# Other places in the step for a comparison, two low parts and the counting of rows in an attention and mixture-of-experts kernel

**Profiler page.** One profiled execution on the slowest core, in us unless ns is written; L12 is line 12 of the kernel. 1 busy time (PEld: TensorE's weight loads), 2 busy tenths in 40 slices (PEclk: granted clock), 3 DMA queues, 4 the chain that ended last, 5 costly groups with the idle time before them and its releaser, 6 DMA issues. The chain is left out here.

```text
span 1106.1 us, 27931 instructions
## 1 busy us (share of the span) xinstructions
PE 841.5 (76%) x8966; PEld 673.3 (61%) x9061; DVE 793.0 (72%) x2041; ACT 656.9 (59%) x1589; POOL 698.3 (63%) x775
## 2 busy tenths in 40 slices
PE   2577888888888888888888888790499999999200
PEld 1355666656666666666666666560399999999200
DVE  4597999999999999999999999654222222222385
ACT  2346566656566666656566566450577777777376
POOL 5554476667666666766666676244187777778575
PEclk9589999999999999999999999995699999999655
DMA  1554466446545654564555455303833323321365
GB/s 56 113 107 88 85 124 119 99 100 123 115 99 109 122 118 93 124 123 97 114 125 111 93 121 119 89 27 113 194 102 83 84 79 83 85 79 52 117 197 164
DMA packets 143100, 117.39 MB, mean 106 GB/s; under 512 B 15104, under 2 KB 136208, under 8 KB 142960
## 3 DMA queue, kind: packets, MB, share of 16 engines
q1 hardware_dynamic: 131856, 94.46, 39.4%
q0 software_dynamic: 8640, 17.97, 5.6%
q10 hardware_dynamic: 2464, 3.18, 1.1%
HBM read 28.03 MB, written 24.31 MB: 47 GB/s over the span
## 5 line engine op out<-in xcount | busy, mean ns | idle before, releaser
L524 ACT ACTIVATE p<-ps_exp 128x512 f32<-128x512 f32 x384 | 229.6, 599 | 254.3 <-PE ps_exp L967 199.6
L393 POOL TENSOR_TENSOR rope_sum<-rope_cos,rope_sin 128x512 f32<-128x512 f32 x128 | 162.3, 1269 | 84.9 <-DVE rope_sin L687 80.1
L651 DVE TENSOR_REDUCE row_max<-ps_max 128x2 f32<-128x512 f32 x256 | 173.5, 680 | 31.0 <-PE ps_max L944 30.7
L1247 POOL DMA_INDIRECT y_dram<-ys,dest x142 | 137.8, 970 | 48.6 <-issue 46.8
L1406 DVE SCALAR_TENSOR_TENSOR dest<-xs,expert_no 128x2 int32<-128x2 f32 x71 | 31.5, 444 | 174.6 <-PE ps_y L1482 173.6
L431 POOL DMA_INDIRECT xs_dram<-x_all,row_no x128 | 134.3, 1049 | 32.5 <-issue 31.2
L942 PE MATMUL ps_max<-k_stack,q_stack 120*128 120x256 f16 x512 | 100.8, 278 | 61.2 <-DVE row_max L654 29.8
L1482 PE MATMUL ps_y<-w_sb,hid 128*128 x1136 | 139.8, 277 | 4.3 <-DMA w_sb<-w 3.1
L1482 PEld LDWEIGHTS ps_y<-w_sb,hid 128*128 128x128 f32 x1136 | 133.7, 193 | 5.6 <-issue 4.8
L1302 ACT ACTIVATE hid<-ps_h,b_sb 128x256 f32<-128x256 f32 x284 | 111.5, 476 | 12.9 <-PE ps_h L1471 12.7
L965 PE MATMUL ps_exp<-q_stack,k_stack 121*128 121x256 f16 x512 | 98.5, 273 | 4.2 <-DMA q_stack<-neg_maxT 0.4
(11 more groups left out here) (190 smaller groups left out, 2079.5 us busy)
## 6 DMA issues: line engine op xcount, KB each, us to landing
k_stack<-parts SPq DMA_DIRECT2D x192, 128.0 KB
q_stack<-parts SPq DMA_DIRECT2D x192, 128.0 KB
xs<-xs_dram SPq DMA_DIRECT2D x71, 132.0 KB, 2.3
y<-y_dram SPq DMA_DIRECT2D x16, 512.0 KB, 4.1
k_stack<-parts SPq DMA_DIRECT2D x96, 64.0 KB
q_stack<-parts SPq DMA_DIRECT2D x96, 64.0 KB
x_in<-x SPq DMA_DIRECT2D x32, 128.0 KB, 4.1
out<-zo SPq DMA_DIRECT2D x16, 256.0 KB, 2.4
```

Of the source, the lines that this page charges most:

```text
L393: g.tensor_tensor(rope_sum[:, s], rope_cos[:, s], rope_sin[:, s], ALU.add if s else ALU.subtract).then_inc(sum_done, 1)
L524: a.activation(dst, ps_exp[:, u % 2], ACT.Exp, scale=SCALE).then_inc(exp_done, 1)
L651: v.tensor_reduce(row_max[:, b.par, 1, h:h + 2], ps_max[:, u % 2].rearrange("p (h t) -> p h t", h=2), AX.X, ALU.max).then_inc(max_done, 1)
L1247: g.indirect_dma_start(out=y_dram, out_offset=bass.IndirectOffsetOnAxis(ap=dest[:, b.slot, r:r + 1], axis=0), in_=ys[:, b.slot, r], in_off ...
```

**Old kernel.**

| what | value |
|---|---|
| median of three runs | 1108.64 us |
| the profiled execution's own time | 1107.9 us |
| its span | 1106.1 us |
| mean granted clock of TensorE | 0.927 |
| TensorE (PE) busy | 841.5 us, 76% |
| VectorE (DVE) busy | 793.0 us, 72% |
| GpSimd (POOL) busy | 698.3 us, 63% |
| ScalarE (ACT) busy | 656.9 us, 59% |

**Reference program.**

```python
x = layernorm(x + attention(x))          # 32 sequences, 256 rows, 128 wide; 16 heads of 8 + 32 rotated
x = layernorm(x + experts(x))            # 8 experts, each row goes to its best 2

# attention, for each sequence
q_rope, k_rope = apply_rope(q_rope, cos, sin), apply_rope(k_rope, cos, sin)
q, k = concatenate([q_content, q_rope]), concatenate([k_content, k_rope])
attn = softmax(where(causal, q @ k.T * scale, -inf))
x1 = layernorm(x + (attn @ v) @ W_o)

# experts, for each row
probs = softmax(x1 @ gate_w.T)
top_w, top_i = top_k(probs, 2)
out = sum over the 2 of top_w * (gelu(x1 @ w1[e] + b1[e]) @ w2[e] + b2[e])
```

**Patch.** In the step of VectorE, `picks`, `keep_expert` and `members` go from sub-step 5 to 7, `place_of`, `picked_of` and `row_no_of` from 8, 9, 10 to 9, 10, 11 (the first of them now behind `norm`), `q_lo(b, 0)` from 11 to 10, ahead of the last rotation, and `q_lo(b, 1)` from 2 to 1, ahead of `resid_of` and the first rotation. On TensorE, `counts_of` goes from sub-step 7 to 8, behind `o_of`.

```diff
@@ step of VectorE
                         if s == 9 and (b := at(-1)):
                             norm(b)
-                        if s == 8 and (b := at(-2)):
+                        if s == 9 and (b := at(-2)):
                             place_of(b)
-                        if s == 9 and (b := at(-2)):
+                        if s == 10 and (b := at(-2)):
                             picked_of(b)
-                        if s == 10 and (b := at(-2)):
+                        if s == 11 and (b := at(-2)):
                             row_no_of(b)
                         if s == 0 and (b := at(3)):
                             split_q(b)
                         if s == 1 and (b := at(3)):
                             split_kv(b)
+                        if s == 1 and (b := at(2)):
+                            q_lo(b, 1)
                         if s == 1 and (b := at(-2)):
                             resid_of(b)
...
-                        if s == 5 and (b := at(-2)):
+                        if s == 7 and (b := at(-2)):
                             picks(b)
                             keep_expert(b)
                             members(b)
-                        if s == 11 and (b := at(3)):
+                        if s == 10 and (b := at(3)):
                             q_lo(b, 0)
-                        if s == 2 and (b := at(2)):
-                            q_lo(b, 1)
@@ step of TensorE
                         if s == 8 and (b := at(-1)):
                             o_of(b)
-                        if s == 7 and (b := at(-2)):
+                        if s == 8 and (b := at(-2)):
                             counts_of(b, at)
```

**After the run.** New time over old: 1.0228, so slower.

The changed kernel takes 1134.49 us (median of four runs, 1134.1 to 1138.54) against 1110.81 us of the kernel before in the same session: a ratio of 1.0228, 95% interval 1.018 to 1.0276. It is slower by 24 us.

The account below looks back on a forecast made before the run. The prediction took the round through the stack transfers, about 21.2 us, as the floor. Two new waits, together about 0.6 us with 0.4 lasting in some 30 steps, gave 1108.6 + 12 = 1121 us, range 1094 to 1140.

Parts of the forecast that it names:

- The floor: Attention loop: round from stack transfers' issues through landing and TensorE's next four sub-steps, again about 21.2 us, nothing shortened.
- the rival of a shorter step, 1090 us: Freed 2.6 us makes both waits vanish, transfers issue sooner, step falls 0.6 us; faster by over 1%: chance 0.18.
- The comparison gives back 1.4 us a step, each low part 0.6 us: VectorE, attention loop: operations placed where GpSimd should interfere less, freeing 2.6 us of VectorE in all.
- The values' matmul comes some 0.2 us later: TensorE: addition to next_row comes about 1.4 us later, VectorE about 1.2 us sooner, so some 0.2 us later.
- The low part waits for the high part: VectorE, ahead of last rotation: waits for ScalarE's high part, delaying TensorE's next rotation from 415.23 to 415.63, 0.4 us.
- Of 0.6 us together, 0.4 should last: Both new waits together about 0.6 us, of which 0.4 expected to last in each step.
- The loss was counted in the steps of the loop alone: Forecast loss: 0.4 us in each of some 30 steps, 12 us added to 1108.6.

**Why the prediction had the direction right and half of the loss.**

**The main cause.** The low part of the first two query groups was put ahead of the last rotation, and there VectorE has to wait for ScalarE's high part: 1.2 us a step, during which the rotation behind it waits too, and with it TensorE's next rotation, 0.53 us a step where it waited for nothing before. With that one operation put back behind the rotation and the rest of the change kept, the kernel took 1109.5 us against 1107.7 us before the change (ratio 1.0009, interval 0.9986 to 1.0032), where the whole change has 1.0228. Moved alone on the kernel before, that operation cost half as much (1120.6 us, ratio 1.0118): the other half needs the rest of the change beside it. With the order kept and only the high part made one sub-step earlier, so that the wait is gone, the mean step fell from 22.41 to 21.71 us (21.64 before the change) and the kernel took 1114.2 us (1107.5 before), 2.1 us of what was left being in the fill. So in the loop the wait is the cost, not the operation's own time. (That edit also takes the high part out from behind ScalarE's copy of the values, so it cuts the round described next in two places at once.)

**How the second wait adds to it.** The values' matmul now stands 1.4 us a step for the addition to next_row, which comes behind the normalisation. ScalarE's copy of the values waits 1.1 us a step for this matmul, and the high part comes behind that copy: with the counting chain put back, the copy's wait is gone and the low part's wait falls from 1.2 to 0.5 us. So in the changed kernel the two waits stand on one round: the maximum of sub-step 9, normalisation, addition, values' matmul, the scores of sub-step 10, ScalarE's exponential, copy and high part, VectorE's low part, last rotation, TensorE's next rotation. With the low part ahead of the rotation, cutting the matmul's wait to 0.7 us, by making the additions ahead of the normalisation, brought the step to 21.67 us. With the low part back behind the rotation the matmul's wait is unchanged, 20.1 us in fourteen steps, and the kernel is as fast as before; it is not shown whether the wait is free there or paid for by the VectorE time that the rest of the change frees. The second is possible, as the counting chain moved alone, with both low parts left in place, did cost 0.75%.

**What holds the step at 21.6 us.** Four kernels (the one before, the one with the low part back, the one with the high part earlier and the one with the additions first) share a step of 21.62 to 21.71 us, though VectorE's busy time in their 26 steps is 546, 505, 505 and 505 us. Single executions of one kernel differ by more than that (the kernel before took 1100.7 to 1112.7 us in its last sixteen), so the order among the four means nothing. There is a floor, and it is not VectorE's work. That it is the round through the stack transfers stays argued: TensorE waits for them in ten, seven, eight and thirteen of fourteen steps of these four, and in eleven of fourteen in two kernels with a longer step (21.88 and 21.99 us), so how often it waits does not tell.

Point by point:

- *The floor: the freed VectorE time buys nothing, since the stack transfers' round is as long as the step.* The outcome held: VectorE's busy time fell by 1.6 us a step and no kernel was faster than the one before, so the rival of a shorter step, 1090 us, fell too. The reason given is not shown.
- *The comparison gives back 1.4 us a step, each low part 0.6 us.* The comparison itself fell from 1.62 to 0.18 us and the low parts from 1.31 to 0.69 us, as forecast. But the cast behind the comparison rose from 0.15 to 0.66 us and the cast of the row numbers from 0.17 to 0.65 us, because both now meet a GpSimd operation: 1.6 us net, not 2.6. At the floor it made no difference.
- *The values' matmul comes some 0.2 us later, as the addition comes 1.4 us later and VectorE 1.2 us sooner.* This term was mis-sized, and no row shows its 1.2 us. VectorE's lead was lost before it reached the addition: the maximum of sub-step 9 waits 0.66 us for TensorE's scores. The matmul waits 1.43 us. Taking the whole chain back from the changed kernel was worth 1.0228 against 1.0134, about 10 us; the step fell by 0.42 us (22.41 - 21.99). So beside the low part's wait the term was worth at least twice what it was given. The chain moved alone cost 9 us (0.3 us a step), and together with the other low part nothing.
- *The low part waits for the high part, which delays TensorE's next rotation by 0.4 us a step.* The mechanism was right, and moved alone it is smaller than forecast: TensorE's next rotation waits 0.24 us a step and the step grows by 0.24 us (21.88 - 21.64). In the changed kernel that rotation waits 0.53 us. The arithmetic took TensorE's sub-step 10 to come when it did before; with the matmul's wait ahead of it the high part comes later, and so does all behind it.
- *Of 0.6 us together, 0.4 should last.* No row supported that discount, and the two do not shrink together, they add to each other. The step grew by 0.77 us (22.41 - 21.64), 19.8 us over 26 steps: more than the 0.3 us of the chain and the 0.24 us of the low part, each moved alone. Of the 0.77 us, 0.53 stand in the trace as the wait of TensorE's rotation; where the rest lies is open.
- *The loss was counted in the steps of the loop alone.* The fill was left out. There little overlaps, and the same order costs more. The first steps of the kernel before, and of the changed one, from 28 us (lines of VectorE, GpSimd and ScalarE):

```profile
28.95 0.68 DVE L687 TENSOR_TENSOR rope_cos<-ps_rope,tables_sb 128x512 f32<-128x512 f32 x1
29.55 0.68 DVE L687 TENSOR_TENSOR rope_sin<-ps_rope,tables_sb 128x512 f32<-128x512 f32 x1
30.63 2.48 POOL L393 TENSOR_TENSOR rope_sum<-rope_cos,rope_sin 128x512 f32<-128x512 f32 x2
...
32.59 1.08 DVE L695 TENSOR_TENSOR parts<-rope_sum,parts 128x512 f16<-128x512 f32 x1 [2.36 <-ACT parts L466]
```

```profile
30.64 1.26 POOL L393 TENSOR_TENSOR rope_sum<-rope_cos,rope_sin 128x512 f32<-128x512 f32 x1
31.93 0.63 ACT L466 ACTIVATE parts<-rope_sum 128x512 f16<-128x512 f32 x1 [1.22 <-POOL rope_sum L393]
32.59 0.69 DVE L695 TENSOR_TENSOR parts<-rope_sum,parts 128x512 f16<-128x512 f32 x1 [3.56 <-ACT parts L466]
33.20 0.68 DVE L687 TENSOR_TENSOR rope_cos<-ps_rope,tables_sb 128x512 f32<-128x512 f32 x1
33.80 0.68 DVE L687 TENSOR_TENSOR rope_sin<-ps_rope,tables_sb 128x512 f32<-128x512 f32 x1
34.56 1.26 POOL L393 TENSOR_TENSOR rope_sum<-rope_cos,rope_sin 128x512 f32<-128x512 f32 x1 [2.67 <-DVE rope_sin L687]
```

  Before, the last rotation ran at 28.95 us and GpSimd made both sums in one go; after, it waits behind the low part until 33.20 us. The low part itself comes at 32.59 us in both. The first stack transfer of the second sequence is 2.4 us late by it (46.03 against 43.65 us), and by the fifth sequence 5.7 us are lost. Every kernel with the low part ahead of the rotation and ScalarE's order as it was is 4.5 to 6.1 us late there, both with the low part behind it are 0.0 and 0.8 us late, and the one with the high part made earlier is 2.1 us late.

So 1121 us was predicted, for 12 us of loss, and 24 us came (26 between the two profiled executions: 20 in the loop, where two waits were taken as 0.4 us a step together and added 0.77, and 6 in the fill, which the sum did not have). The direction came from the right waits. The size missed by half, and the forecast lacked the two things that made the rest: that the waits add up on one round, and the fill.

**What to carry to other kernels.**

An operation moved ahead of another in one engine's list takes over the other's start: before moving it, look up when its own input ends, not only how long it takes, and whether what now stands behind it feeds another engine. In a pipeline over several engines, what a wait costs depends on what else stands on its round: here the moved counting cost nothing in one order and 10 us in another; so test moves apart and together. And count the steps in which the pipeline fills by themselves: the same order cost 0.8 us in a full step and 2.4 us in the first.

**What the runs showed of the hardware.**

- A VectorE operation that loses to GpSimd can be passed over again. In the kernel before, the comparison of 32 numbers began at 405.22 us under GpSimd's rope_sum (404.90 to 406.17 us) and ended at 406.84 us, behind x_split, GpSimd's next (406.12 to 406.79 us). With the chain back and both low parts moved it took 1.92 us in the mean of fourteen. Started 0.01 us ahead of x_split it takes 0.18 us. The Trainium skill, "SBUF — State Buffer", section "SBUF: two separate sides", says that VectorE and GpSimd share a pair of ports as an exclusive lock, which goes to whichever starts first, for its whole instruction; by that rule the comparison's 0.18 us are the win and its wait for rope_sum the loss, and the trace agrees. That x_split then went first as well is a measurement of this case.
- Not only operations with two inputs are held. The cast of two numbers a partition, with one input, took 0.66 us beside x_split where it had taken 0.15, and ended at 397.74 us, 0.03 us behind it; the cast of four row numbers took 0.65 us beside rope_sum. The Trainium skill, "SBUF — State Buffer", section "Who interferes with whom", lists copies and casts among the operations that can take the shared pair, when their operands meet its conditions; these two rows agree. With the counting chain moved alone, the comparison and the first cast ran between two GpSimd operations, at 409.99 and 410.09 us, and took 0.17 and 0.15 us. Moving an operation out of GpSimd's way therefore leaves its neighbours to be looked at.
